# First product of row group 0 mixed with the output projection; the residual sum ahead of the next statistics; value evictions queued later

## What was changed

- In the first stage the multiplication that evicts the values is kept in a list and queued on VectorE behind the next tile's statistics; a third PSUM bank serves these projections.
- The output projection becomes a sequence of parts. Seven of its rounds run as before; the rest, 62 parts less three, is spread over the 32 steps of the first product of row group 0.
- In a round the sum of the tile before comes ahead of the projection and the statistics of the next one. The sum adds the plain input, loaded into the tile of the sum itself; the pass on ScalarE that centred the input is gone. The missing shift is kept per tile in `nmx` and added to the shift of the last norm.
- PSUM holds two projection accumulators instead of three, beside two banks of the first product. The second product uses the same accumulators, and the first product four banks from step 32 on.
- Six of eight loads of w2 are issued where all eight were; the last two follow when the sums' tiles, which now lie there, are free.
- The GELU chain is one step longer; buffers are laid out anew. Weight and input loads no longer wait for the end of the stages before.

The diff, without the layout of SBUF:

```diff
...
@@ -185,13 +184,14 @@
         S = [ps(st_b, f"S{i}", 1024, F32) for i in range(3)]
         st_b.close()
         st_c = contextlib.ExitStack()
-        pW = [ps(st_c, f"pW{i}", 1024, F32) for i in range(3)]
-        pU = [ps(st_c, f"pU{i}", 1024, BF16) for i in range(2)]
+        pW = [ps(st_c, f"pW{i}", 1024, F32) for i in range(2)]
+        pF = [ps(st_c, f"pF{i}", 512, F32) for i in range(2)]
+        st_u = contextlib.ExitStack()
+        pU = [ps(st_u, f"pU{i}", 1024, BF16) for i in range(2)]
+        st_u.close()
+        pF += [ps(st_c, f"pF{i}", 512, F32) for i in range(2, 4)]
         st_c.close()
-        st_f = contextlib.ExitStack()
-        pO = [ps(st_f, f"pO{i}", 1024, F32) for i in range(2)]
-        pF = [ps(st_f, f"pF{i}", 512, F32) for i in range(2)]
-        st_f.close()
+        pO = pW
 
 
         t_load = {0: dma("sync", xst[0][:], x_d[0:128, :], "x0")}
...
@@ -281,8 +281,9 @@
 
 
         pjn = {"i": 0}
-        pjs = {"banks": pj_a, "free": [None, None], "ev": "scalar"}
+        pjs = {"banks": pj_a, "free": [None] * 3, "ev": "scalar"}
         ksn = {"i": 0}
+        evict_later = []
         kstfree = [None] * 4
         kq_t = {}
         v_t = {}
...
@@ -347,12 +348,16 @@
 
                 dst = zv[:, o, blk * 8:blk * 8 + 8, 0:64]
                 f8 = (hp * 2 + o) * 8
-                t2 = put("vector", lambda io: io.tensor_tensor(
-                    out=dst, in0=pj[b][:].rearrange("p (t c) -> p t c", t=8),
-                    in1=vfac[:, f8:f8 + 8].unsqueeze(2).broadcast_to([128, 8, 64]), op=ALU.mult),
-                    after=[t, t_c, gate()], inc=True)
-                pjfree[b] = t2
-                v_t[hp, o, blk] = t2
+
+                def evict(t=t):
+                    pjfree[b] = v_t[hp, o, blk] = put("vector", lambda io: io.tensor_tensor(
+                        out=dst, in0=pj[b][:].rearrange("p (t c) -> p t c", t=8),
+                        in1=vfac[:, f8:f8 + 8].unsqueeze(2).broadcast_to([128, 8, 64]), op=ALU.mult),
+                        after=[t, t_c, gate()], inc=True)
+                if pjs["ev"] == "scalar":
+                    evict_later.append(evict)
+                else:
+                    evict()
                 yield 0
 
             def zfill():
...
@@ -488,6 +493,9 @@
 
         for t in range(32):
             k, t_r = ln_a(t, t_load[t])
+
+            while evict_later:
+                evict_later.pop(0)()
             if pend:
                 ln_b(*pend)
             if t + NX - 1 < 32:
...
@@ -544,8 +554,8 @@
 
 
         Sfree = [t_ev0] * 3
-        pjs["banks"], pjs["free"], pjs["ev"] = [pj_b], [t_ev0], "vector"
-        accfree[0] = t_ev0
+        pjs["banks"], pjs["free"], pjs["ev"] = [pj_b], [t_ev1], "vector"
+        accfree[0] = t_ev1
         per = len(steps) // HP
         cost = lambda i: 0.19 + 2 * (512 - low(steps[i][2], steps[i][3])) * 0.00083
 
...
@@ -608,10 +622,8 @@
                 behind += 1
             if rest == 0 and t_w2 is None:
                 proj_end = ("t", cnt["t"])
-                for f in range(0, 32, 4):
-                    t_w2 = dma("gpsimd", w2s[:, f * 1024:(f + 4) * 1024].rearrange("p (f d) -> p f d", f=4),
-                               w2_d[f * 128:(f + 4) * 128, :].rearrange("(f p) d -> p f d", p=128),
-                               "w2", [proj_end])
+                for f in range(0, 24, 4):
+                    t_w2 = load_w2(f, "w2", [proj_end])
         masked(len(steps) - 2)
         masked(len(steps) - 1)
         for i in range(behind, len(steps)):
...
@@ -621,12 +633,12 @@
 
 
         ctx3 = ctx[:].rearrange("p (t c) -> p t c", t=NP)
-        xl2T4 = xl2T[:].rearrange("p (g c n) -> p g c n", g=NG, c=8)
+        xl2T3 = [b[:].rearrange("p (c n) -> p c n", c=8) for b in xl2T]
         pUfree = [t_ctx, t_ctx]
         un = {"i": 0}
-        pWfree = [t_ctx] * 3
-        ctxTfree, xinfree, xmfree, xl2free = ([t_ctx, t_ctx] for _ in range(4))
-        x2free = [[t_ctx], [t_ctx]]
+        pWfree = [t_ctx] * 2
+        ctxTfree, xl2free = [t_ctx, t_ctx], [t_ctx, t_ctx]
+        x2free = [[proj_end]] * 4
         C = {}
         t_x2s = {}
         t_x2T = {}
...
@@ -642,8 +654,8 @@
             return u, tm
 
         def c_load(j):
-            C[j, "x"] = dma("sync", xin[j % 2][:], x_d[2 * j * 128:(2 * j + 1) * 128, :], f"xi{j % 2}",
-                            [xinfree[j % 2]])
+            C[j, "x"] = dma("sync", x2[j % 4][:], x_d[2 * j * 128:(2 * j + 1) * 128, :], f"xi{j % 4}",
+                            x2free[j % 4])
 
         def c0(j):
             u, tm = c_transpose(ctx3[:, j, :], [t_ctx])
...
@@ -651,9 +663,10 @@
                      after=[tm, ctxTfree[j % 2]], inc=True)
             pUfree[u] = te
             C[j, "ct"] = te
+            C[j, "left"] = tm
 
         def c_wo(j):
-            b, w = j % 2, j % 3
+            b, w = j % 2, j % 2
             t = None
             for c in range(8):
                 for hf in range(2):
...
@@ -670,39 +683,35 @@
             C[j, "a"] = t
 
         def c_sta(j):
-            w = j % 3
+            w = j % 2
             k, tk = stats((pW[w][:, 0:512], pW[w][:, 512:1024]), [C[j, "a"]])
             C[j, "k"] = k
-            C[j, "r"] = stats2(k, tk, neg=True)
-
-        def c_xm(j):
-            b, k = j % 2, C[j, "k"]
-            C[j, "xm"] = put("scalar", lambda io: io.activation(
-                out=xm[b][:], in_=xin[b][:], func=AF.Identity, bias=nm[k][:], scale=1.0),
-                after=[C[j, "r"], C[j, "x"], xmfree[b]], inc=True)
-            xinfree[b] = C[j, "xm"]
+            C[j, "r"] = stats2(k, tk)
+            t = put("gpsimd", lambda io: io.tensor_scalar(
+                out=rs[k][:, 2:3], in0=mv[k][:, 0:1], scalar1=-1.0, scalar2=None, op0=ALU.mult), inc=True)
+            C[j, "nm"] = put("gpsimd", lambda io: io.tensor_tensor(
+                out=nmx[:, j:j + 1], in0=rs[k][:, 2:3], in1=rs[k][:, 0:1], op=ALU.mult), after=[t], inc=True)
 
         def c_x2(j):
-            b, w, k = j % 2, j % 3, C[j, "k"]
+            b, w, k = j % 4, j % 2, C[j, "k"]
             t = None
             for hf in range(2):
                 sl = slice(hf * 512, (hf + 1) * 512)
                 t = put("vector", lambda io, sl=sl: io.scalar_tensor_tensor(
-                    out=x2[b][:, sl], in0=pW[w][:, sl], scalar=rs[k][:, 0:1], in1=xm[b][:, sl],
-                    op0=ALU.mult, op1=ALU.add), after=[C[j, "xm"], C[j, "r"]] + x2free[b], inc=True)
+                    out=x2[b][:, sl], in0=pW[w][:, sl], scalar=rs[k][:, 0:1], in1=x2[b][:, sl],
+                    op0=ALU.mult, op1=ALU.add), after=[C[j, "x"], C[j, "r"]], inc=True)
             pWfree[w] = t
-            xmfree[b] = t
-            slot_free[k] = [t]
+            slot_free[k] = [t, C[j, "nm"]]
             t_x2s[j] = dma("sync", x2_d[j * 128:(j + 1) * 128, :], x2[b][:], f"xs{b}", [t])
             k2, tk = stats((x2[b][:, 0:512], x2[b][:, 512:1024]), [t])
             C[j, "k2"] = k2
             C[j, "r2"] = stats2(k2, tk, neg=True)
 
         def c_xl(j):
-            b, k = j % 2, C[j, "k2"]
+            b, k = j % 4, C[j, "k2"]
             t = put("scalar", lambda io: io.activation(
-                out=xl2[b][:], in_=x2[b][:], func=AF.Identity, bias=nm[k][:], scale=rs[k][:, 0:1]),
-                after=[C[j, "r2"], xl2free[b]], inc=True)
+                out=xl2[j % 2][:], in_=x2[b][:], func=AF.Identity, bias=nm[k][:], scale=rs[k][:, 0:1]),
+                after=[C[j, "r2"], xl2free[j % 2]], inc=True)
             slot_free[k] = [t]
             C[j, "xl2"] = t
             x2free[b] = [t_x2s[j], t]
...
@@ -716,32 +725,47 @@
         def c_xte(j):
             u, tm = C[j, "xt"]
             te = put("scalar", lambda io: io.copy(
-                out=xl2T4[:, NG - 1 - j // 4, :, (j % 4) * 128:(j % 4 + 1) * 128],
+                out=xl2T3[j // 4][:, :, (j % 4) * 128:(j % 4 + 1) * 128],
                 in_=pU[u][:].rearrange("p (c n) -> p c n", c=8)), after=[tm], inc=True)
             pUfree[u] = te
             t_x2T[j] = te
 
-        c_load(0)
-        c_load(1)
-        c0(0)
-        for n in range(NP + 4):
+        def c_parts(n):
+
+            if 0 <= n - 1 < NP:
+                c_x2(n - 1)
+                yield
             if n + 1 < NP:
                 c0(n + 1)
+                yield
             if n < NP:
                 c_wo(n)
                 c_sta(n)
+                yield
+            if 0 <= n - 2 < NP:
+                c_xl(n - 2)
+                if n + 2 < NP:
+                    c_load(n + 2)
+                if n == NP - 1:
+                    load_w2(24, "w2b", x2free[0] + x2free[1])
+                yield
             if 0 <= n - 3 < NP:
                 c_xt(n - 3)
-            if 0 <= n - 1 < NP:
-                c_xm(n - 1)
-                c_x2(n - 1)
-                if n + 1 < NP:
-                    c_load(n + 1)
-            if 0 <= n - 2 < NP:
-                c_xl(n - 2)
-            if 0 <= n - 3 < NP:
```

(111 more changed lines are left out.)

## What the kernel has to compute

```python
x = x + layernorm(attn(layernorm(x), Wq, Wk, Wv, Wo, bo))   # x: (4, 4096, 1024) f32
x = x + layernorm(ffn(layernorm(x), w1, b1, w2, b2))

def attn(x, Wq, Wk, Wv, Wo, bo):         # 16 heads of 64, causal, ALiBi slopes
    scores = q @ k.T - slope * |i - j|   # masked above the diagonal
    return softmax(scores / 8) @ v (heads joined) @ Wo + bo

def ffn(x, w1, b1, w2, b2):              # 1024 -> 4096 -> 1024
    h = float2fix(x @ w1 + b1, 8)        # rounded to multiples of 1/256
    h = float2fix(piecewise_linear_gelu(h), 8)   # 33 breakpoints on [-4, 4]
    return float2fix(h @ w2 + b2, 8)
```

## Baseline

| | |
|---|---|
| median of 3 runs | 1282.68 us (1282.1 to 1283.87) |
| profiled execution, its own time | 1281.48 us |
| its span on the slowest core | 1279.9 us |
| TensorE busy | 1171.9 us (92%) |
| ScalarE busy | 995.8 us (78%) |
| VectorE busy | 753.2 us (59%) |
| GpSimd busy | 152.5 us (12%) |

### One profiled run, no edit

One profiled execution on the slowest core, in us unless ns is written; L12 is line 12 of the kernel. 1 busy time (PEld: TensorE's weight loads), 2 busy tenths in 40 slices (PEclk: granted clock), 3 DMA queues, 4 the chain that ended last, 5 costly groups with the idle time before them and its releaser, 6 DMA issues.

```text
span 1279.9 us, 27181 instructions; the slowest of 8 cores (1272.6 to 1279.9 us)
## 1 busy us (share of the span) xinstructions
PE 1171.9 (92%) x11328; PEld 645.1 (50%) x11328; DVE 753.2 (59%) x1606; ACT 995.8 (78%) x1217; POOL 152.5 (12%) x341
## 2 busy tenths in 40 slices
PE   3878999999999999999988995668999999999996
PEld 2555656656666566566654452223444444444443
DVE  7766543332434333343422894998888888888842
ACT  3538999999999999999996785888777777777710
POOL 4430010010101000000010441000000011000010
PEclk9989999999999999999998997999999999999999
DMA  9932543353533313111169765332333333433211
GB/s 266 273 119 47 96 69 57 66 84 59 90 57 65 68 29 55 26 27 35 25 104 181 221 220 175 99 91 83 108 107 107 110 112 109 123 124 107 74 67 66
DMA packets 62726, 128.00 MB, mean 100 GB/s; under 512 B 9222, under 2 KB 26118, under 8 KB 61964
## 3 DMA queue, kind: packets, MB, share of 16 engines
q1 hardware_dynamic: 53756, 101.10, 26.0%
q0 software_dynamic: 8848, 25.17, 13.8%
HBM read 117.84 MB, written 25.17 MB: 112 GB/s over the span
## 4 chain that ended last, share of the span: by engine, by line
PE 77%; ACT 12%; DVE 6%; DMA 3%; issue 1%; SPq 0%; POOL 0%; DVEq 0%; POOLq 0%; ACTq 0%
PE pO L871 17%; PE pF L799 13%; PE pjb L308 12%; PE S L397 9%; PE acc L450 9%; PE pjb L340 8%; ACT P L413 6%; PE pW L660 3%; PE pja L308 2%; DMA xst<-x_full 2%; ACT cu L814 1%; ACT g L832 1%; ACT g L829 1%; ACT hq L857 1%; PE pT L271 1%; DMA xin<-x_full 1%
## 5 line engine op out<-in xcount | busy, mean ns | idle before, releaser
L413 ACT ACTIVATE P<-S,biasT 128x1024 bf16<-128x1024 f32 (+1 forms) x576 | 563.3, 1083 | 21.0 <-PE S L397 19.3
L799 PE MATMUL pF<-xl2T,w1s 128*128 128x512 bf16 x1024 | 260.0, 382 | 30.1 <-ACT cu L814 25.6
L871 PE MATMUL pO<-w2s,hq 128*128 128x512 bf16 x1024 | 253.0, 379 | 0.0
L450 PEld LDWEIGHTS acc<-V,P 128*128 128x128 bf16 x4352 | 163.5, 98 | 53.9 <-DVE ctx L468 10.9
L397 PE MATMUL S<-Q,K 64*128 64x512 bf16 (+3 forms) x1280 | 175.3, 351 | 13.6 <-ACT P L413 11.8
L450 PE MATMUL acc<-V,P 128*128 128x66 bf16 x4352 | 181.1, 194 | 3.6 <-DVE ctx L468 2.0
L799 PEld LDWEIGHTS pF<-xl2T,w1s 128*128 128x128 bf16 x1024 | 98.4, 98 | 160.4 <-ACT cu L814 39.9
L308 PE MATMUL pjb<-xlT,W 128*128 128x512 bf16 x648 | 167.0, 381 | 2.1 <-DVE kst L318 0.8
L871 PEld LDWEIGHTS pO<-w2s,hq 128*128 128x128 bf16 x1024 | 100.2, 98 | 120.8
L829 ACT ACTIVATE g<-cs 128x512 f32<-128x512 int32 x128 | 80.5, 629 | 69.3 <-DVE cs L821 69.2
L318 DVE CAST kst<-pjb 128x512 bf16<-128x512 f32 x81 | 56.0, 691 | 132.5 <-PE pjb L308 128.7
(11 more groups left out here) (75 smaller groups left out, 1054.7 us busy)
## 6 DMA issues: line engine op xcount, KB each, us to landing
w1s<-w1bf SPq DMA_DIRECT2D x128, 256.0 KB, 2.6
xst<-x_full SPq DMA_DIRECT2D x32, 512.0 KB, 8.5
K<-kst SPq DMA_DIRECT2D x128, 64.0 KB, 2.1
Q<-kst SPq DMA_DIRECT2D x128, 64.0 KB, 2.4
w1bf<-w POOLq DMA_DIRECT2D x32, 256.0 KB, 4.6
w2s<-w POOLq DMA_DIRECT2D x8, 1024.0 KB, 31.9
xin<-x_full SPq DMA_DIRECT2D x16, 512.0 KB, 4.3
x2scr<-x SPq DMA_DIRECT2D x16, 512.0 KB, 3.0
```

The source lines that it names most:

```text
L413: t = put("scalar", lambda io: io.activation(out=P3[:, :, c0:512], in_=S[s][:].rearrange("p (o c) -> p o c", o=2)[:, :, c0:512], func=AF.E ...
L450: io.matmul(acc[:, q * 66:(q + 1) * 66], P[p][:, at:at + 128], zv[:, o, j, hh, :], start=st, stop=sp, skip_group_check=True),
L799: t = put("tensor", lambda io, c=c: io.matmul(pF[b][:], w1s[n % 4][:, c * 128:(c + 1) * 128], xl2T4[:, NG - 1 - g, c, :], start=(c == 0), ...
L871: put("tensor", lambda io, ft=ft, hf=hf: io.matmul(pO[b][:, hf * 512:(hf + 1) * 512], slot_of(g, ft, tl), w2s[:, ft * 1024 + hf * 512:ft * ...
```

## Expected

The prediction took VectorE to bound the mixed projection and first product. It took 12 us off there (172 for 184) and 6 us off the first stage, 18 us in all, giving 1265 us, range 1253 to 1276.

## Timing with the edit

Change in run time: -2.3%.

The changed kernel takes 1253.39 us (median of 4 runs, 1252.08 to 1254.4) beside 1283.14 us for the kernel before in the same runs: a ratio of 0.9768, 95% interval 0.9751 to 0.9785, so 29.75 us less. Executions in which the cores of a die were granted a lower clock and took longer are left out of every time, ratio and difference here. The profiled executions differ by 27.5 us in span (1279.9 and 1252.4).

The account below looks back on a forecast made before the run.

Parts of the forecast that it names:

- VectorE as the bound of the mix: First output projection to paired products: mixing makes VectorE the bound, which owes 150 us of the 184.
- mixing 12 us: First output projection to paired products: 172 us with projection and first product mixed, 12 less than 184.
- The first stage, forecast 6 us: Input normalisation: statistics ahead of the value eviction and a third projection bank recover 6 us of 12.4 us of waits.
- The step that failed: First product: 2.5 us of VectorE a step; the rest of the 184 us is input load, drain and first fill.
- The mixed stretch, forecast 129 us: Nine projection tiles mixed with 32 first-product steps: 9 x 4.4 + 80 = 120 us, 129 with about 8% for handovers.
- Seven lone rounds at 5.4 us: Seven projection tiles run alone: 4.4 us plus 1 us waiting for GpSimd's root, 7 x 5.4 = 38 us.
- the forecast had 43: First projection to first mixed step: 38 us for seven lone tiles and 5 us to the first statistics.
- The forecast's strongest case for slower: In-order queues couple: mixed steps 5 us, lone tiles 7, the stretch 214 us for 184, 1307 us in all; slower 0.05.

## Looking back

### Why the prediction was right, and which of its terms were mis-sized

It forecast faster, 1265 us with a range of 1253 to 1276; 1253.39 lies at the lower edge. The direction was right, and so was VectorE as the bound of the mix. Both gains were taken too small, and the credit went to the wrong part: the forecast gave mixing 12 us, and a kernel without any mixing measured the same as the change. So that the time came inside the range is in part luck: the longer GELU chain, which the forecast left out, gave what it had put down to mixing.

**Main cause.** Most of the 29.75 us comes from two repairs of waits inside engine queues. The first-stage part alone, the next statistics ahead of the value eviction with a third bank, measured 0.9914 of the kernel before, 11.0 us. The other 19 us lie behind the attention, and there the GELU chain made one step longer gives the most by itself: alone it took the kernel before from 1280.09 to 1268.09 us, and putting it back to its old length in the changed kernel cost 7 to 10 us (0.9848 for 0.9768). Early loads, with the end of w2 held back, gave 4.6 us (0.9964). Undoing the mixing alone costs 10 to 14 us (0.9874), but the layout that allows the mixing costs about as much: with two accumulators and the sum ahead of the statistics a round of the projection takes 5.57 us instead of 4.78, which is 12.6 us in 16 rounds. With mixing and that layout both left out, the centring pass back, and the rest kept, the kernel measured 0.9782 (0.9768 to 0.9795), not told apart from the change at 0.9768 (0.9751 to 0.9785).

**The first stage, forecast 6 us: right in mechanism, too small.** The mechanism was that VectorE, in order, stood before an eviction that waits for TensorE, with ready statistics behind it. A third bank alone gave 1.0002, so a bank was not what was missing. The term was read from 12.4 us of waits and halved. These waits fell to 2.8 us, and the first output projection came 10.9 us earlier (680.72 for 691.64).

**The step that failed: that mixing is what fills VectorE's idle time in the first product.** The forecast took the step for 2.5 us of VectorE's work and put the idle time down to the drain and the loads around the stage. It had no term for the longer chain, though the diff shows it. In the kernel before, the step was 2.83 us (the forecast counted 7.25 steps in 20 us from matmul records; by the chain there are 7.07), with VectorE busy 18.17 of 20 us and TensorE 13.51: no engine was full. What set the step was a ring, ScalarE's GELU waiting 0.49 us for VectorE's split and VectorE's split waiting 0.26 us for ScalarE's eviction. Taking the GELU a step later opens the ring: 2.48 us a step with VectorE busy 20.00 of 20 us, with nothing mixed in.

**The mixed stretch, forecast 129 us (120 of VectorE's work and 8% for handovers): too long.** VectorE did become the bound: it is busy 89.21 of 90 us from 749 to 839 us. The whole stretch, from the first step of the first product at 730.50 to the second product at 849.17, took 118.7 us, with VectorE busy 109.85. So the 8% were about right for the whole, though nearly all of it lies at the two ends and only 1% in the middle. Too large was the work: by 849.17 VectorE had ended 28 of the 32 chains, and the others run on beside the second product. With the chain put back to its old length the stretch took 126.07 us, and VectorE was busy 95% of its middle.

**Seven lone rounds at 5.4 us: right.** These rounds of the projection run before the mixing starts. They take 5.57 us; each sum waits for GpSimd's root, 1.12 us, where the forecast had put 1. What the forecast did not draw from it is that these rounds are a price of the mixing: 0.79 us a round. No run separates the fewer accumulators from the new order in that price.

**Loads.** The input loads left the chain, as the forecast had it. Not forecast: the first load of w1 is issued at 724.42 us, behind the rounds' loads and stores on SyncE, and held the chain for 5.95 us at the entry to the mix. With it the stretch from the first projection to the first step took 49.8 us, where the forecast had 43. This and the 129 us that were 118.7 are errors of opposite sign: 168.5 us in all for 172.

**The forecast's strongest case for slower** priced a mixed step at 5 us and a lone round at 7. The lone rounds took 5.57 us, and the whole stretch from the first projection to the second product 168.5 us, where that case had 214.

The parts alone sum to 11.0 + 12.0 + 4.6 = 27.6 us, and together, without mixing, they measured 0.0218 x 1279.4 = 27.9 us. What stays open: whether the first-stage order needs the third bank, and how much of the change's own gain is the removed centring pass; neither was measured alone.

### What to carry to other kernels

Where two engines in a loop both look nearly full and neither is, look in the order of time for a ring: A waits a fraction of a microsecond for B, B for A, every step. Taking one operand a step later can give what mixing in other work gives; here it needed a new order of calls and one more step at the end, and no new buffer. Price every edit of a diff by itself, and what a new overlap makes slower elsewhere (fewer accumulators, another order) before crediting it. An instruction that waits for another engine belongs behind the ready work of its queue: here that order, with a third bank, was worth 11.0 us.

### What the runs showed of the hardware

A transfer moved off the chain can come back through another: with the end of w2 loaded right behind the projection, a w1 load took 12.61 us on the chain instead of 4.11.

TensorE came out of its idle time at the entry to the mix at half rate. The chain of the kernel after:

```profile
730.50 3.57 PE pF L824 x8
...
743.22 1.74 PE pF L824 x8
```

After 8 us without a matmul the eight of the first step took 3.57 us, 0.446 each, and later 1.74 us, 0.218 each; the granted clock was 0.50 of full speed from 730.6 to 733.9 us and 1.00 from 738 to 743 us. The slow matmuls are at the 1.2 GHz level, the later ones at 2.4.
